# Gated experts: the weighted sum over eight experts split between ScalarE with GpSimd and VectorE

### What is the reference?

```python
fx = x.reshape(S, Cx)                      # S = 8192 tokens, C = H = 128, E = 8, K = 2
shared_out = _swiglu(fx @ w_shared_in) @ w_shared_out
probs = jax.nn.softmax(fx @ w_gate + gate_bias, axis=-1)
top_val, top_idx = jax.lax.top_k(probs, K)
wdense = jnp.zeros((S, E), probs.dtype).at[jnp.arange(S)[:, None], top_idx].add(top_val)
hid = _swiglu(fx @ w1_shared)
routed_out = jnp.zeros_like(shared_out)
for e in range(E):
    routed_out = routed_out + wdense[:, e:e + 1] * (hid @ w2[e])
return (shared_out + routed_out).reshape(Bx, Tx, Cx)
```

### What was edited?

ScalarE multiplies the columns of experts 0 to 3 with the token's weight, from PSUM into SBUF (`scaled`), 16 instructions a block, and copies the shared output (`so`). GpSimd sums the four scaled parts and the shared output into `partial`. VectorE accumulates experts 4 to 7 on top of `x` into `acc`, and one block later adds `partial`. The routed steps 0 and 2 now wait for ScalarE, 1 and 3 for VectorE. PE's order and ScalarE's order change, and the last stage takes no moments of its result.

```diff
--- before.py
+++ after.py
@@ -951,6 +951,7 @@
     blocks = c["tiles"] // BT
     H = w["shared_out"].shape[0]
     HALF = NE // 2
+    PAIR = 2
     with nc.cleanup_on_exit(), ExitStack() as ctx:
         sb = lambda name, shape, dt=F32: ctx.enter_context(nc.sbuf_tensor(tag + name, shape, dt))
         sem = lambda n: nc.alloc_semaphore(tag + n)
@@ -963,15 +964,22 @@
         logit, prob, left, cand, pick1, pick2 = (sb(n, [P, BT, NE]) for n in ("logit", "prob", "left", "cand", "pick1", "pick2"))
         weight = sb("weight", [P, 2, BT, NE])
         peak, total = sb("peak", [P, BT]), sb("total", [P, BT])
-        fresh, summed, added, add, measure, close = updater(c, ctx, tag, BT)
+        acc = sb("acc", [P, BT, D])
+        scaled = sb("scaled", [P, 2, PAIR, HALF, D])
+        sums = sb("sums", [P, PAIR, HALF // 2, D])
+        so = sb("so", [P, 2, BT, D])
+        partial = sb("partial", [P, BT, D])
+        fresh, stats, fresh_moments = sb("fresh", [P, BT, D]), sb("stats", [P, BT, 6]), sb("fresh_moments", [P, BT, 2])
         ps_xt, ps_ab, ps_r, ps_so = c["psum"][:, 0], c["psum"][:, 1:3], c["psum"][:, 3:7], c["psum"][:, 7]
         ps_logit = ps_xt[:, 0:BT * NE].rearrange("p (t e) -> p t e", e=NE)
 
-        weights, stored, rstd_done, centred, dve_chain, gate_chain = (
-            sem(n) for n in ("weights", "stored", "rstd_done", "centred", "dve_chain", "gate_chain"))
-        xh_done, xt_ps, xt_sb, logit_ps, logit_sb, exp_in, exp_out, ab_ps, gate_sb, hid_done, so_ps, r_ps, r_used, weighed = (
+        weights, stored, rstd_done, centred, dve_chain, gate_chain, pool_chain = (
+            sem(n) for n in ("weights", "stored", "rstd_done", "centred", "dve_chain", "gate_chain", "pool_chain"))
+        xh_done, xt_ps, xt_sb, logit_ps, logit_sb, exp_in, exp_out, ab_ps, gate_sb, hid_done = (
             sem(n) for n in ("xh_done", "xt_ps", "xt_sb", "logit_ps", "logit_sb", "exp_in", "exp_out", "ab_ps", "gate_sb",
-                             "hid_done", "so_ps", "r_ps", "r_used", "weighed"))
+                             "hid_done"))
+        so_ps, so_sb, r_ps, by_act, by_dve, partial_done, weighed, added, summed, measured = (
+            sem(n) for n in ("so_ps", "so_sb", "r_ps", "by_act", "by_dve", "partial_done", "weighed", "added", "summed", "measured"))
         n_weights = 16 * 6
         GATE = 16
         take_roots, take_rstd = rstd_steps(c, tag, double=False)
@@ -1018,7 +1026,7 @@
             def shared(n, u):
                 pe.wait_ge(hid_done, n * 2 + 1)
                 if later(n):
-                    pe.wait_ge(summed, n)
+                    pe.wait_ge(so_sb, n)
                 for t in range(BT):
                     ins = nc.tensor.matmul(ps_so[:, t * P:(t + 1) * P], hid[:, u, 0, t * P:(t + 1) * P], w_so[:, :], start=True, stop=True)
                 ins.then_inc(so_ps, 1)
@@ -1026,13 +1034,11 @@
             def routed(n, u, k):
                 if k == 0:
                     pe.wait_ge(hid_done, n * 2 + 2)
-                if k >= 2:
-                    pe.wait_ge(r_used, n * 4 + k - 1)
-                elif later(n):
-                    pe.wait_ge(r_used, n * 4 + k - 1)
-                for t in range(2):
-                    tile, half = (k // 2) * 2 + t, k % 2
-                    ins = nc.tensor.matmul(ps_r[:, (k % 2) * 2 + t], hid[:, u, 1, tile * P:(tile + 1) * P],
+                if k >= 2 or later(n):
+                    pe.wait_ge(by_dve if k % 2 else by_act, n * 2 + k // 2)
+                for t in range(PAIR):
+                    tile, half = (k // 2) * PAIR + t, k % 2
+                    ins = nc.tensor.matmul(ps_r[:, half * PAIR + t], hid[:, u, 1, tile * P:(tile + 1) * P],
                                            w2[:, half * HALF:(half + 1) * HALF, :].rearrange("p e d -> p (e d)"), start=True, stop=True)
                 ins.then_inc(r_ps, 1)
 
@@ -1045,13 +1051,13 @@
 
             def unit(n, u):
                 shared(n, u)
+                logits(n + 1, 1 - u)
                 routed(n, u, 0)
-                logits(n + 1, 1 - u)
+                hidden(n + 1, 1 - u, 0)
                 routed(n, u, 1)
-                hidden(n + 1, 1 - u, 0)
                 routed(n, u, 2)
+                hidden(n + 1, 1 - u, 1)
                 transpose_x(n + 2)
-                hidden(n + 1, 1 - u, 1)
                 routed(n, u, 3)
 
             each_pair(pe, blocks, unit)
@@ -1063,10 +1069,33 @@
                     pool.wait_ge(xt_ps, n)
                 normalise_by_pool(pool, nc, c, xh, n, c["rstd"], centred, BT).then_inc(xh_done, 1)
 
+            def gather(n, u, half, step, settle):
+                pool.wait_ge(by_act, n * 2 + half + 1)
+                if half:
+                    settle()
+                step(nc.gpsimd.tensor_tensor(sums[:, :, :, :], scaled[:, half, :, 0:HALF // 2, :], scaled[:, half, :, HALF // 2:, :], ALU.add))
+                settle()
+                step(nc.gpsimd.tensor_tensor(sums[:, :, 0, :], sums[:, :, 0, :], sums[:, :, 1, :], ALU.add))
+                settle()
+                pool.wait_ge(so_sb, n + 1)
+                if later(n):
+                    pool.wait_ge(summed if out_dram is None else added, n)
+                here = slice(half * PAIR, (half + 1) * PAIR)
+                step(nc.gpsimd.tensor_tensor(partial[:, here, :], sums[:, :, 0, :], so[:, u, here, :], ALU.add))
+                settle()
+                pool.sem_inc(partial_done, 1)
+
+            def unit(n, u):
+                step, settle, steps = chain(pool, pool_chain, n * 6)
+                norm(n + 2)
+                gather(n, u, 0, step, settle)
+                gather(n, u, 1, step, settle)
+                assert steps() == 6
+
             pool.wait_ge(rstd_done, 1)
             norm(0)
             norm(1)
-            each_pair(pool, blocks, lambda n, u: norm(n + 2))
+            each_pair(pool, blocks, unit)
 
         @block.scalar
         def _(act):
@@ -1077,6 +1106,12 @@
                     act.wait_ge(ab_ps, (n - 1) * 2)
                 nc.scalar.activation(xt[:, u], ps_xt, ACT.Copy).then_inc(xt_sb, 1)
 
+            def copy_so(n, u):
+                act.wait_ge(so_ps, n + 1)
+                if later(n, 2):
+                    act.wait_ge(partial_done, (n - 1) * 2)
+                nc.scalar.activation(so[:, u].rearrange("p t d -> p (t d)"), ps_so, ACT.Copy).then_inc(so_sb, 1)
+
             def silu(n, k):
                 act.wait_ge(ab_ps, n * 2 + k + 1)
                 if later(n):
@@ -1087,15 +1122,35 @@
                 act.wait_ge(exp_in, n + 1)
                 nc.scalar.activation(prob[:, :, :], logit[:, :, :], ACT.Exp).then_inc(exp_out, 1)
 
-            def ahead(n, u):
-                exp(n)
-                silu(n, 0)
-                copy_xt(n + 1, 1 - u)
-                silu(n, 1)
+            def scale(n, u, half):
+                if half == 0:
+                    act.wait_ge(weighed, n + 1)
+                act.wait_ge(r_ps, n * 4 + 2 * half + 1)
+                if later(n):
+                    act.wait_ge(partial_done, n * 2 + half - 1)
+                for t in range(PAIR):
+                    for e in range(HALF):
+                        tile = half * PAIR + t
+                        ins = nc.scalar.activation(scaled[:, half, t, e, :], ps_r[:, t, e * D:(e + 1) * D], ACT.Copy,
+                                                   scale=weight[:, u, tile, e:e + 1])
+                ins.then_inc(by_act, 1)
 
             copy_xt(0, 0)
-            ahead(0, 0)
-            each_pair(act, blocks, lambda n, u: ahead(n + 1, 1 - u))
+            exp(0)
+            silu(0, 0)
+            copy_xt(1, 1)
+            silu(0, 1)
+
+            def unit(n, u):
+                copy_so(n, u)
+                scale(n, u, 0)
+                exp(n + 1)
+                silu(n + 1, 0)
+                scale(n, u, 1)
+                silu(n + 1, 1)
+                copy_xt(n + 2, u)
+
+            each_pair(act, blocks, unit)
 
         @block.vector
         def _(dve):
@@ -1137,32 +1192,51 @@
                 elif i == 14:
                     g_step(nc.vector.tensor_tensor(pick1[:, :, :], pick1[:, :, :], pick2[:, :, :], ALU.add))
                 else:
+                    if later(n, 2):
+                        dve.wait_ge(by_act, n * 2 - 2)
                     nc.vector.tensor_tensor(weight[:, u, :, :], prob[:, :, :], pick1[:, :, :], ALU.mult).then_inc(weighed, 1)
 
-            def add_shared(n):
-                dve.wait_ge(so_ps, n + 1)
-                add(n, ps_so.rearrange("p (t d) -> p t d", t=BT))
-                dve.wait_ge(summed, n + 1)
-                dve.wait_ge(weighed, n + 1)
-
-            def add_routed(n, u, k, step, settle, between=None):
-                dve.wait_ge(r_ps, n * 4 + k + 1)
+            def accumulate(n, u, half, step, settle, between):
+                dve.wait_ge(r_ps, n * 4 + 2 * half + 2)
+                if half == 0:
+                    dve.wait_ge(weighed, n + 1)
```

(62 more changed lines are left out.)

### Where does the old version spend its time?

One profiled execution on the slowest core, in us unless ns is written; L12 is line 12 of the kernel. 1 busy time (PEld: TensorE's weight loads), 2 busy tenths in 40 slices (PEclk: granted clock), 3 DMA queues, 4 the chain that ended last, 5 costly groups with the idle time before them and its releaser, 6 DMA issues. The chain is left out here.

```text
span 4375.9 us, 121868 instructions
## 1 busy us (share of the span) xinstructions
PE 3960.5 (91%) x40048; PEld 2736.7 (63%) x40048; DVE 2984.5 (68%) x10726; ACT 2553.0 (58%) x6591; POOL 1284.7 (29%) x1697
## 2 busy tenths in 40 slices
PE   4999997989988899999999997879999999999887
PEld 3666665667755566666666664436777777777543
DVE  6999996568865555555555556976566656566699
ACT  4999995322222566666666663226666666666422
POOL 2222222233322433233333332103333333333211
PEclk9999998999999899999999998999999999999999
DMA  5444342000000211111111110000000000000000
GB/s 105 41 38 40 37 41 27 0 8 0 0 3 6 30 22 23 21 23 24 24 24 24 24 24 16 0 20 1 1 1 1 0 1 0 1 1 1 14 17 17
DMA packets 137177, 76.40 MB, mean 17 GB/s; under 512 B 10896, under 2 KB 135216, under 8 KB 136368
## 3 DMA queue, kind: packets, MB, share of 16 engines
q1 hardware_dynamic: 136880, 72.44, 13.4%
HBM read 14.74 MB, written 4.19 MB: 4 GB/s over the span
## 5 line engine op out<-in xcount | busy, mean ns | idle before, releaser
L2131 PE MATMUL banks<-r_kt,r_spread 128*32 128x256 f32 x8224 | 618.4, 391 | 55.4 <-ACT r_prob L1930 26.9
L1930 ACT ACTIVATE r_prob<-banks,r_nmax 128x256 f32<-128x256 f32 x1026 | 463.1, 521 | 327.6 <-DVE r_nmax L2013 319.1
L681 POOL TENSOR_SCALAR c_prob<-c_prob,c_share 128x128 f32<-128x128 f32 (+1 forms) x1024 | 427.3, 428 | 753.9 <-DVE c_share L798 753.9
L2013 DVE TENSOR_REDUCE r_nmax<-banks 128x2 f32<-128x512 f32 x513 | 353.4, 689 | 348.7 <-PE banks L2137 334.8
L724 ACT ACTIVATE c_prob<-c_sc,c_nmax 128x128 f32<-128x128 f32 (+1 forms) x1028 | 457.7, 447 | 42.5 <-DVE c_nmax L788 41.0
L379 ACT ACTIVATE a_prob<-a_sc,a_nmax 128x256 f32<-128x256 f32 x1026 | 452.0, 507 | 44.4 <-DVE a_nmax L451 41.1
L451 DVE CUSTOM_DVE_ANT_0 a_sc<-banks,a_bias 128x256 f32<-128x256 f32 x1028 | 388.1, 418 | 67.0 <-PE banks L551 54.8
L788 DVE CUSTOM_DVE_ANT_0 c_sc<-banks,c_mask 128x128 f32<-128x128 f32 (+1 forms) x1028 | 323.8, 353 | 126.3 <-PE banks L883 67.5
L2020 DVE COPY r_pt<-banks 128x512 f32<-128x512 f32 x256 | 275.8, 1077 | 124.2 <-PE banks L2147 124.2
L561 PE MATMUL banks<-ident,a_prob 128*128 128x128 f32 x2048 | 314.1, 276 | 28.3 <-ACT a_pt L388 18.0
L2147 PE MATMUL banks<-ident,r_prob 128*128 128x128 f32 x2048 | 336.6, 287 | 0.0
(11 more groups left out here) (283 smaller groups left out, 8403.1 us busy)
## 6 DMA issues: line engine op xcount, KB each, us to landing
a_stack<-a_parts SPq DMA_DIRECT2D x408, 64.0 KB
r_stack<-r_parts SPq DMA_DIRECT2D x408, 64.0 KB
x_stream<-in_x SPq DMA_DIRECT2D x8, 512.0 KB, 7.2
a_bias<-in_a_bias SPq DMA_DIRECT2D x4, 1024.0 KB, 8.6
out<-x_stream SPq DMA_DIRECT2D x16, 256.0 KB, 2.3
g_w<-in_g_w SPq DMA_DIRECT2D x2, 512.0 KB
f_w<-in_f_w SPq DMA_DIRECT2D x4, 128.0 KB
g_w_in<-in_g_in SPq DMA_DIRECT2D x2, 256.0 KB
```

Source lines behind the costliest of these rows:

```text
L681: ins = nc.gpsimd.tensor_scalar(prob[:, at, span], prob[:, at, span], 0.0, share[:, at, t:t + 1], ALU.add, ALU.mult)
L1930: ins = nc.scalar.activation(prob[:, s % 2, i, :], ps_s[:, s % 2, i * SEQ:(i + 1) * SEQ], ACT.Exp, bias=nmax[:, s % 2, i:i + 1], scale=-1.0)
L2013: nc.vector.tensor_reduce(nmax[:, s % 2, :], ps_s[:, s % 2].rearrange("p (i k) -> p i k", i=2), AX.X, ALU.min).then_inc(m_done, 1)
L2131: nc.tensor.matmul(ps_s[row:row + width, s % 2, i * SEQ:(i + 1) * SEQ], spread[:, u, q0 + j].rearrange("p h t -> p (h t)"), kt[:, u, :], s ...
```

### How fast was the old version?

| | us |
|---|---|
| kernel, median of 3 runs | 4381.15 (4375.41 to 4385.93) |
| the profiled execution's own time | 4377.7 |
| its span | 4375.9 |
| VectorE busy in the span | 2984.5 |
| TensorE busy in the span | 3960.5 |
| first and last L1154 instruction starts | 2682.8 and 4370.7 |

### What did the forecast say?

A ring of waits across engines, no longer VectorE, was to bound each gated block: its terms summed to 15.25 us, 0.6 less than before, saving 19 us over 32 blocks plus 2 for moments, hence 4360 us, range 4334 to 4394.

### Faster or slower?

Change in run time: +0.31%.

The changed kernel takes 4392.57 us (4390.46 to 4395.03) against 4377.43 us for the kernel before, measured beside it: a ratio of 1.0031 with a 95% interval of 1.002 to 1.0042. It is slower by 15 us. The forecast was 4360 us, faster, with a range up to 4394.

What follows compares the result with a forecast made beforehand.

Steps and rivals of the forecast that it cites:

- the ring: Gated-stage block: cycle from routed step 3 through ScalarE's scaling, exp, silu and VectorE's accumulation back to it, 15.25 us.
- VectorE stops being the bound: Gated stages: VectorE's work, bounding a 15.87 us block before, falls to some 9 to 11 us.
- Eight scalings take 2.3 us: ScalarE's scaling of the first half of a block: 0.29 us each for 128 columns, eight taking 2.3.
- strongest way to the other side: Scalings take 385 ns each, handoffs and loop ends 0.3 us more: block 16.35 us, kernel 4397; slower given 0.22.
- The multiply and the first accumulation take 3.7 us: VectorE's part of the ring, gate steps in between: 3.7 us, read from 4174.53 to 4178.23.
- GpSimd lies beside the ring: Gated stages: GpSimd, given six additions a block, was left out of the ring's terms.
- The sum: All ring terms together: 15.25 us a block, 0.6 less than before, 19 us over 32 blocks.
- shared, logits and the two routed steps: TensorE's terms in the ring: routed 1.9 us twice, shared and logits together 1.8.
- loads, exp and silu: ScalarE's terms in the ring: exp to the end of silu 2.15 us, one more table load 1.3.
- handoffs: Passing work between engines on the ring: adds 0.2 us a block.
- The moments of the first gated stage lie beside the ring: First gated stage: its moments add nothing to the ring's block time.
- the 2 us of the last stage's moments: End of the last gated stage: moments left out behind the last block give 2 us more gain.

### Why was the prediction wrong?

The kernel became 15 us slower, where 4360 us, 17 us less than the kernel before, had been forecast, because GpSimd's new additions stop VectorE inside the ring of waits that the change made. The ring was forecast: it runs through routed step 3, the scaling on ScalarE, exp and silu with two table loads, and VectorE's multiply and accumulation. The stop was not: multiply and accumulation take 4.84 us in it instead of the 3.7 counted, so a block takes 16.2 us where it took 15.8 before. Three measurements carry this. With GpSimd's normalisation and second set of additions moved to the time when VectorE waits, and all work kept, the changed kernel fell from 4393 to 4348 us. With GpSimd's additions cut to one column it fell to 4346. With ScalarE's two table loads a block taken away, by putting silu in the place of exp, it fell to 4315 us, while the kernel before, without the same loads, stayed at 4376 (its own was 4377).

- *VectorE stops being the bound.* Right. In 251 us of the last gated stage it is busy 155 us, not 232.
- *The block becomes a ring over TensorE, ScalarE and VectorE with both table loads in it.* Right, and shown by taking the loads away: 78 us for 32 blocks is 2.4 us each.
- *Eight scalings take 2.3 us.* Nearly right: they take 2.17. One lasts 0.36 to 0.42 us, which is more than the 0.29 counted and as much as the forecast's strongest way to the other side gave it, but started back to back they overlap. The Trainium skill, "ScalarE: Activation LUTs", section "What ACT_TABLE_LOAD costs", gives 186 ns plus 0.833 ns a column, 93 ns for each pointer operand and an overlap of 93 ns; an estimate from that page is 386 ns for one and 2.4 us for eight, and the trace's median of 386 ns agrees.
- *The multiply and the first accumulation take 3.7 us, and GpSimd lies beside the ring.* This is the step that failed. In the changed kernel the part takes 4.84 us, 1.14 more. Semaphores make GpSimd wait for ScalarE's scaling, and the next scaling and VectorE's last addition wait for GpSimd, but in the blocks read none of these waits holds the ring up. What does is something else: while GpSimd's additions run, gate steps with two SBUF operands stand still, 1.17 and 0.62 us instead of 0.18. The Trainium skill, "SBUF — State Buffer", section "SBUF: two separate sides", says that a VectorE instruction with two SBUF inputs and a GpSimd instruction that reads SBUF share a port pair, that the one that starts first holds it for the whole instruction, and that the other is blocked; the trace agrees, as the stretched steps end within 0.06 us of GpSimd's addition, while the accumulations between them, with one operand in PSUM, keep their 0.34 us.
- *The kernel before had shown it.* The 3.7 us were taken from a block of the kernel before, and one such collision is already in them, with GpSimd's normalisation. The gate step `g_prob` times `g_total` took 481 ns there, where its neighbours took 180:

```profile
L1130 DVE TENSOR_TENSOR g_prob<-g_prob,g_total 128x32 f32<-128x32 f32 x13 | 6.2, 481 | 0.0
```

  In the changed kernel, where GpSimd is at rest at that point, the step takes 182 ns. Without any collision the part is 3.4 us, as measured with the GpSimd work moved.
- *The second accumulation was left out of the ring.* The weights that the scaling waits for are finished only with it, so the ring has a second way: step 3, second accumulation, weights, scaling. In the two blocks read it was the longer one once (16.33 us) and the way by the logits once (16.07 us). GpSimd's normalisation collides there too (0.50 us on average for a step of 0.18), but this counts only in the blocks that go that way.
- *The sum.* 15.25 us a block were forecast. In the block of 16.07 us, which goes the forecast way, shared, logits and the two routed steps take 5.5 us (5.6 forecast), the scaling 2.2 (2.3), loads, exp and silu 3.4 (3.45), handoffs 0.1 (0.2), and multiply and accumulation 4.85 (3.7). So every other term was right or a little too high, and the one missed outweighed them. With the collisions moved off the ring a block takes 14.7 us, and the kernel is 44.4 / 32 = 1.4 us a block shorter; multiply and accumulation alone give 4.84 - 3.4 = 1.4.
- *The moments of the first gated stage lie beside the ring.* Right: a block takes 16.22 us there and 16.17 in the last stage, which takes none.
- *The ends.* The gated stages grew by 11.2 and 11.3 us, of which the blocks give 6 each. Only the 2 us of the last stage's moments had been counted there. In the last stage it takes 20.2 us from the start of the last gate front (the first softmax steps of a block) to the end, before 15.1, though part of this comes back at the start, where the first blocks come sooner. Two things outside the gated stages hide part of the loss: the causal attention stage is 6 us shorter, for a cause that is open, and the stages ahead 1.7.
- *The strongest way to the other side* was put at 4397 us, 4 us from the result, but for slower scalings and handoffs. The time was near, the mechanism was another. That the result lies inside the forecast's range is luck in the same sense.

### What carries over to other kernels?

When work moves off the busiest engine, write down the cycle of waits that remains and what the new helper does at each moment of it: an engine whose semaphores never hold the cycle up can still stop it, as GpSimd did here with VectorE's small steps (1.17 us instead of 0.18). Small instructions that take two or more times as long as their twins in the same trace can mark such a collision, and moving the helper's work to a time when its neighbour waits can decide whether the offload pays. Here that turned a loss of 0.3% into a gain of 0.65%.

### What did the runs show of the hardware beyond what was expected?

- TensorE's clock fell in blocks with pauses of little over 2 us, and not in all of them. In the kernel before, pauses of up to 1.8 us left the granted clock at 1.00. With ScalarE's exp and silu put ahead of the scaling, TensorE was idle 2.4 to 3.1 us ahead of one routed step in the last stage, and the four records of that step took 3.0 to 3.7 us in all 15 blocks, instead of 1.88. With TensorE's old order it was idle 2.17 us ahead of another step, and that step took more than 3 us in 9 of 15 blocks and 1.98 in six. One pause of 2.19 us in the changed kernel (ahead of 4134.40) was followed by 1.98 us too, so the length of the pause alone does not decide. The granted clock of the stretch was 0.88 and 0.91, and the kernels were 24 and 23 us slower than the changed one.
- The collision can stretch GpSimd's instruction instead of VectorE's. With the GpSimd work moved, one of its additions of 128x512, 1.27 us elsewhere, took 1.65 us where VectorE's addition with two SBUF operands had started 0.16 us ahead of it (4213.76 and 4213.60).
- After a table load of 1.28 us ScalarE goes on at once: exp ends at 4196.39, the load starts at 4196.41 and silu at 4197.70. The Trainium skill, "ScalarE: Activation LUTs", section "What ACT_TABLE_LOAD costs", adds a drain of about 1.38 us to each switch; no such time shows in this trace, neither ahead of the load nor behind it.
- The causal attention stage, whose code is the same, takes 1167.5 us in the kernel before and 1168.6 in its variant without table loads, but 1160.4 to 1163.7 in every kernel with the changed gated stage. Six us that the changed kernel gains back come from there. The cause is open.
